# The same instructions in another order: token tiles and expert tiles interleaved anew on all five engines

## The chip, the cores and the metric

The kernel runs on one core of one Trainium2 chip. The metric is the device time of one execution in microseconds, from the program's first to its last work on that core; lower is better.

## The reference, cut to what matters

2,048 tokens (32 sequences of 64) with 256 features pass through two layers. The first is self-attention and cross-attention with a gated MLP, in which each token takes the weights of one of two experts: `vm` picks them by the token's type and that of the next token.

```python
vm = expert_mask(token_type_ids)[..., None]
x = rms_norm(hidden_states, ln_in_w)
mixed = jnp.where(vm, x @ v_qkv, x @ l_qkv)        # 256 -> 3*256
q, k, v = ...                                      # 16 heads of 16, rotary on q and k
ctx = sdpa(q, k, v, causal=True)
hidden_states = residual + jnp.where(vm, ctx @ v_dense, ctx @ l_dense)
ci = rms_norm(hidden_states, ln_post_cross_w)
cctx = sdpa(heads(ci @ cq_w), ck, cv, causal=False)   # 16 heads of 8, keys from the context
hidden_states = hidden_states + cctx @ cdense_w
mi = rms_norm(hidden_states, ln_post_attn_w)
v_out = silu(mi @ v_gate) * (mi @ v_up) @ v_down   # 256 -> 688 -> 256; l_out alike
hidden_states = hidden_states + jnp.where(vm, v_out, l_out)
```

The second layer projects the context to a memory, attends to it, gates the result with a sigmoid, adds it and normalizes:

```python
memory_proj = memory @ W_mem.T
attn = softmax(hidden @ memory_proj.T / sqrt(256))
fused = hidden + sigmoid([hidden, attn @ memory_proj] @ W_gate + b_gate) * (attn @ memory_proj)
out = rmsnorm(fused) * norm_w
```

## The kernel before

Tokens are cut into 16 tiles of 128 (two sequences each). Products in which accuracy matters are done as three products of a high and a low part in fp32r: a `hi` copy by ScalarE, a `lo` residual by VectorE. So each weight passes through a raw buffer (`load_w` on SyncE's queue, four buffers), `wsplit` on ScalarE (hi) and `wsplit` on VectorE (lo), which counts the semaphore `wsplit_lo`.

Experts: a token needs one expert's weights only. VectorE ranks the tokens by expert (`rank`, `rank2`, `rank3` for the QKV products of tiles 4 to 15, `rank4` to `rank6` for the MLP). GpSimd scatters rows to DRAM by these slots (`x_sort`, twelve indirect DMAs, and later `sort` for the MLP's input), SyncE reads the sorted rows back (`q_in`, `m_in`), TensorE works on tiles of one expert each (`q_T`, `q_qk`, `q_v` for QKV, `miT`, `gu0` to `gu2`, `hT0`, `hT1`, `down` for the MLP), the results are stored sorted (`q_st`, `m_out`) and gathered back by token (`get`, `h3_in`). The first four tiles go through QKV unsorted, with both experts.

A token tile's chain is: `rope`, `qkT` (transposes of q and k), `score_a` and `score` (32-row products), VectorE's maximum and subtraction, ScalarE's exponential, `probT` (transposes of the probabilities), `pv`, `ctxT`, `dense`, `h1T`, `cproj`, then the cross-attention with `cscore_a`, `cscore`, `cprobT`, `cpv`, `cctxT`, `cdense`. The tiles alternate between two sets of buffers (tile number modulo 2), each with three banks of PSUM; the experts' tiles share two further banks. The last stage (`mem`, `h3T`, `hw`, `mscore`, `attnT`, `mctx`, `gate`, `fuse`, `fin`, `store`) is the second layer.

The order is written out by hand: `ORDER` holds for each of ten stretches (W0 to W7, MID, L1) and each engine a string of steps `name:index`, and each engine's program emits its steps in that order. The names of the stretches have no meaning for the chip; an engine runs its list from end to end.

```python
def run(who, eng, steps):
    for tag, order in ORDER:
        for name, i in [s.split(":") for s in order.get(who, "").split()]:
            if name in steps:
                steps[name](*divmod(int(i), TILES))
```

Between engines semaphores alone keep order: a step waits for what it reads and for the buffer it writes. So a step that waits holds up every later step of its engine. On SyncE a step is a DMA issue with its waits, for example:

```python
def load_raw(k):
    if k >= NSTAGE:
        sp.wait_ge(S["wsplit_lo"], k - NSTAGE + 1)
def q_in(n, t):
    s = index(n, t)
    if s >= N_BOTH:
        sp.wait_ge(S["sx"], 16 * N_SORT)      # all twelve sorts have landed
```

Lines in the profile: 1423 to 1425 the three products of a split product, 1461 `q_T`, 1515 the score products, 1542 `probT` and `cprobT`, 1556 `pv` and `cpv`, 1591 `h1T`, 1645 `miT`, 1669 and 1672 `gu`, 1683 `hT`, 1712 and 1714 `mem`, 1725 `h3T`. VectorE: 1058 the start of `rank`, 1054 the end of `rank3`, 1084 and 1090 `wsplit`, 1120 `q_out`, 1158 and 1160 the softmax's maximum and subtraction, 1188 the end of `dense`. ScalarE: 801 and 834 the exponentials of self- and cross-attention. SyncE: 624 `q_in`, 684 to 689 the six DMAs of `load_wb`.

Of the kernel before, what the change touches and what calls it, by code (L numbers as in the profile page):

```python
# [92 lines left out]
def xattn_kernel(nc, d, out):  # L93
    ctx = ExitStack()
    with ctx:
# [270 lines left out]
        def landed(k):  # L366
# [21 lines left out]
                    q_sq:0 wsplit:0 q_T:0 q_sq:1 wsplit:1 wsplit:2 wsplit:3 wsplit:4 q_T:1 q_T:2 wsplit:5 q_out:0 rope:0
                    q_sq:2 q_out:2 qkT:0 qkT:1 q_out:4 score:0 score:1 probT:0 probT:1 q_T:3 rope:1 q_sq:3 q_out:6 ctxT:0
                    q_sq:4 q_T:4 ctxT:1 q_sq:5 q_out:8 q_T:5 h1T:0 wsplit:6 h1T:1 dense:0 dense:1 cproj:0 cproj:1 q_sq:6  # L390
                    q_sq:7 q_T:6 q_out:9 cscore:0 q_T:7 cscore:1 cprobT:0 q_out:10 wsplit:7 wsplit:8 wsplit:9 cprobT:1
# [1418 lines left out]
```

## Time and profile before

| | us |
|---|---|
| median of 3 timed runs | 465.4 |
| lowest and highest | 463.79 and 465.65 |
| span of the profiled execution, first to last instruction | 474.5 |
| TensorE busy in it | 413.4 (87%) |
| VectorE busy | 353.4 (74%) |
| ScalarE busy | 246.2 (52%) |
| GpSimd busy | 130.4 (27%) |

The profiled execution is a separate one; its span is the time that is known of it, and it is 9.1 us above the median of the timed runs. Times in the rows below count from its first instruction. Busy shares overlap, since the engines run side by side; a busy TensorE is a modelled figure, as its matmuls are pipelined.

### The profile page before, as it was taken

To read this page: it belongs to the slowest core of one execution; us is meant where nothing else is said; L and a number is where in the kernel's file an instruction comes from. 1 tells how busy PE (TensorE), PEld (TensorE's weight loads), DVE (VectorE), ACT (ScalarE), POOL (GpSimd) and SP (SyncE) were. 2 spreads that over 40 slices of the span, in tenths; PEclk is the share of its full clock that TensorE was granted. 3 is DMA by queue.
4 is the path that set the end of the run, shared out by engine and by line. 5 is a ranking of instruction groups with operands and counts; after the bars stand their busy time and mean duration, and the time that the engine had idled before them with its cause. 6 is when DMAs were issued, how large, how long until landed. Compare 5 with 4: busy or idle time off the path is not lost. (4 is left out here: it accounts for less than half of the span.)

```text
span 474.5 us, 10882 instructions
## 1 busy us (share of the span) xinstructions
PE 413.4 (87%) x3844; PEld 329.4 (69%) x3844; DVE 353.4 (74%) x810; ACT 246.2 (52%) x707; POOL 130.4 (27%) x246
## 2 busy tenths in 40 slices
...
DMA packets 27458, 39.44 MB, mean 83 GB/s; under 512 B 3984, under 2 KB 21520, under 8 KB 27408
## 3 DMA queue, kind: packets, MB, share of 16 engines
...
## 5 line engine op out<-in xcount | busy, mean ns | idle before, releaser
L1158 DVE TENSOR_REDUCE mx<-xyz 128x8 f32<-128x512 f32 x64 | 43.7, 682 | 13.6 <-PE xyz L1515 12.1
L1542 PE MATMUL xyz<-cst,E 128*128 128x128 f32 x256 | 37.0, 282 | 12.5 <-ACT E L834 7.2
L1160 DVE TENSOR_TENSOR E<-xyz,mx 128x512 f32<-128x512 f32 x64 | 44.2, 691 | 2.2
L1542 PEld LDWEIGHTS xyz<-cst,E 128*128 128x128 f32 x256 | 28.4, 142 | 20.7 <-ACT E L834 11.9
L870 ACT ACTIVATE th<-b_ps,mrh 128x256 f32<-128x256 f32 (+1 forms) x45 | 20.1, 449 | 42.2 <-PE b_ps L1672 42.1
L1515 PE MATMUL xyz<-kT,qT 32*64 32x128 f32 (+1 forms) x768 | 35.1, 317 | 4.6 <-PE xyz L1515 4.0
L1669 PE MATMUL b_ps<-w_gu_hi,ms_hi 128*128 (+2 forms) x90 | 36.6, 407 | 1.9 <-DVE hid L1244 1.6
L1556 PEld LDWEIGHTS xyz<-vb,kT 128*64 128x64 f32 x1024 | 33.2, 143 | 5.3 <-issue 4.8
L1556 PE MATMUL xyz<-vb,kT 128*64 128x18 f32 (+1 forms) x1024 | 35.0, 223 | 1.2 <-DVE kT L1210 0.5
L1669 PE MATMUL b_ps<-w_gu_lo,ms_hi 128*128 (+2 forms) x90 | 33.4, 371 | 0.0
L261 POOL TENSOR_TENSOR qk<-E 128x256 f32<-128x256 f32 x16 | 14.0, 877 | 65.9 <-DVE E L1140 65.7
L1515 PEld LDWEIGHTS xyz<-kT,qT 32*64 32x64 f32 x768 | 19.1, 130 | 17.7 <-PE xyz L1515 9.5
L1383 POOL TENSOR_TENSOR mvar<-mss,pow_eps 128x1 f32<-128x1 f32 x17 | 3.2, 189 | 94.1 <-ACT m_sqr L850 88.7
L1423 PE MATMUL b_ps<-w_qkv_hi,xs_hi 128*128 (+2 forms) x68 | 25.5, 376 | 2.9 <-DVE xs_lo L1099 2.3
L801 ACT ACTIVATE E<-E 128x512 f32<-128x512 f32 x32 | 19.9, 629 | 15.7 <-DVE E L1160 14.2
L1423 PE MATMUL b_ps<-w_down_hi,hidT_hi 128*128 (+1 forms) x90 | 26.6, 295 | 0.2 <-DVE hidT_lo L1254 0.2
L1236 DVE SCALAR_TENSOR_TENSOR th<-th,b_ps 128x256 f32<-128x256 f32 (+1 forms) x45 | 17.4, 386 | 11.6 <-ACT th L870 11.1
L1672 PE MATMUL b_ps<-w_gu_hi,ms_lo 128*128 (+2 forms) x90 | 26.0, 370 | 0.0
...
L1424 PE MATMUL b_ps<-w_down_lo,hidT_hi 128*128 (+1 forms) x90 | 25.1, 279 | 0.0
L1425 PE MATMUL b_ps<-w_down_hi,hidT_lo 128*128 (+1 forms) x90 | 25.1, 279 | 0.0
L834 ACT ACTIVATE E<-E,rstd 128x512 f32<-128x512 f32 x32 | 22.0, 715 | 5.6 <-DVE E L1160 5.4
...
## 6 DMA issues: line engine op xcount, KB each, us to landing
...
xm<-h_rows SPq DMA_DIRECT2D x17, 128.0 KB, 2.0
h_rows<-xm SPq DMA_DIRECT2D x17, 128.0 KB, 2.2
...
out_dram<-over_gu_lo SPq DMA_DIRECT2D x16, 128.0 KB
xq<-x_rows SPq DMA_DIRECT2D x13, 128.0 KB, 2.5
...
ctxT_a<-in_ctxT_dram SPq DMA_DIRECT2D x8, 128.0 KB, 3.0
```

The costliest lines, as they stand in the source:

```text
L834: act.activation(E[t][:, b * 512:(b + 1) * 512], E[t][:, b * 512:(b + 1) * 512], ACT.Exp, scale=rstd[:, 1, t:t + 1]).then_inc(S["cexp"], 1)
L870: act.activation(th[i % 2][:, 0:w], m_banks(m)[j % 2][:, 0:w], ACT.Tanh, scale=mrh[:, m % 2:m % 2 + 1]).then_inc(S["th_ready"], 1)
L1158: dve.tensor_reduce(mx[:, t, heads], s, AX.X, ALU.max).then_inc(max_ready, 1)
L1160: dve.tensor_tensor(E[t][:, b * 512:(b + 1) * 512].rearrange("p (h k) -> p h k", k=SEQ), s, mx[:, t, heads].unsqueeze(2).to_broadcast([P, ...
L1423: pe.matmul(o, sh, mh, start=start, stop=False)
L1424: pe.matmul(o, sh, ml, start=False, stop=False)
L1425: return pe.matmul(o, sl, mh, start=False, stop=stop)
L1515: last = pe.matmul(xy[t][q, hp, o:o + w], qT[t][rows, c, q], kT[t][rows, (2 * c + b) * w:(2 * c + b + 1) * w], start=not masked, stop=True ...
L1542: last = pe.transpose(xy[t][:, a // 4, (a % 4) * P:(a % 4 + 1) * P], E[t][:, a * P:(a + 1) * P], ident)
L1556: last = pe.matmul(yz[t][q, a, 0:2 * (hd + 1)], pT[t][:, k, q], vb[t][:, b, a, :, HD - hd:HD + 1], start=True, stop=True)
L1669: pe.matmul(o, ms[m % 2][0][:, c, :], weights(s, c), start=(c == 0 and s == 0), stop=False)
L1672: last = pe.matmul(o, ms[m % 2][1][:, c, :], weights(0, c), start=False, stop=(c == HC - 1))
```

## The change

Only `ORDER` differs. Every engine emits the same steps, in another sequence. Cut to the stretches that matter most (old lines `-`, new lines `+`):

```diff
 ("W0", dict(
   sp
-    load_types:0 load_ln:0 load_id:0 q_in:0 q_in:1 load_cst:0 load_w:0 load_w:1 load_w:2 load_w:3
-    load_xs:2 q_in:2 load_ca:0 load_zero:0 load_w:4 load_w:5 load_xs:3 q_in:3 load_xs:1 load_wa:0 load_w:7
-    q_in:4 q_in:5 q_in:6 load_w:6 load_w:9 load_x:0
+    load_cst:0 load_types:0 load_id:0 load_w:0 load_ln:0 load_w:1 q_in:0 q_in:1 load_w:2 load_w:3
+    q_in:2 load_xs:2 load_xs:3 load_xs:1 load_zero:0 q_in:3 load_wa:0 load_w:4 load_x:0 load_w:5
+    load_w:7 load_w:6 load_w:9 load_ca:0 load_wb:0 q_in:4 q_in:5
   dve
-    route_t:0 pos:0 q_T:0 wsplit:0 wsplit:1 rank:0 table:0 wsplit:2 wsplit:3 q_out:0 rank2:0 q_T:1 rank3:0
-    q_out:1 rope:0 q_T:2 q_out:2 q_out:3 rope:1 qkT:0 qkT:1 q_out:4 score:0 score:1 q_out:5 probT:0
-    probT:1 q_T:3 pv:0 rank4:0 wsplit:4 pv:1 wsplit:5 q_out:6 ctxT:0 q_out:7 q_T:4 ctxT:1 q_out:8 rank5:0
+    route_t:0 pos:0 rank:0 q_T:0 table:0 wsplit:0 wsplit:1 wsplit:2 wsplit:3 rank2:0 q_T:1 rank3:0
+    q_out:0 q_out:1 rope:0 q_out:2 q_T:2 q_out:3 rope:1 qkT:0 wsplit:4 qkT:1 score:0 q_out:4 wsplit:5
+    q_out:5 probT:0 score:1 q_T:3 pv:0 rank4:0 probT:1 q_out:6 ctxT:0 q_out:7 pv:1 q_T:4 ctxT:1
...
   pool
-    q_sq:0 q_sq:1 x_sort:4 x_sort:5 x_sort:6 rope:0 x_sort:7 rope:1 q_sq:2 x_sort:8 x_sort:9 x_sort:10
-    x_sort:11 x_sort:12 x_sort:13 x_sort:14 x_sort:15 q_sq:3 q_sq:4 q_sq:5 q_sq:6 dense:0 dense:1
+    q_sq:0 q_sq:1 x_sort:4 x_sort:5 x_sort:6 rope:0 x_sort:7 x_sort:8 rope:1 q_sq:2 x_sort:9 x_sort:10
+    x_sort:11 q_sq:3 x_sort:12 x_sort:13 x_sort:14 x_sort:15 q_sq:4 q_sq:5 dense:0 q_sq:6 dense:1
   pe
-    q_T:0 table:0 rank:0 q_T:1 q_v:0 q_qk:0 q_v:1 q_T:2 q_qk:1 q_qk:2 q_v:2 q_v:3 q_qk:3 q_qk:4 q_v:4
-    qkT:0 qkT:1 score_a:0 score_a:1 score:0 score:1 q_v:5 q_qk:5 probT:0 probT:1 q_T:3 pv:0 q_qk:6 pv:1
-    ctxT:0 q_v:6 q_qk:7 q_v:7 ctxT:1 q_T:4 q_v:8 q_qk:8 q_T:5 dense:0 dense:1 q_v:9 h1T:0 h1T:1 cproj:0
+    rank:0 q_T:0 q_T:1 table:0 q_qk:0 q_v:0 q_v:1 q_T:2 q_qk:1 q_qk:2 q_v:2 q_qk:3 q_v:3 q_v:4 q_qk:4
+    qkT:0 score_a:0 qkT:1 score:0 score_a:1 q_qk:5 score:1 q_v:5 probT:0 q_T:3 pv:0 probT:1 q_qk:6
+    q_v:6 ctxT:0 q_qk:7 pv:1 q_v:7 dense:0 q_T:4 ctxT:1 q_v:8 dense:1 h1T:0 q_T:5 h1T:1 q_v:9 q_qk:8
...
 ("W1", dict(
   pe
-    cscore_a:2 q_T:16 cscore_a:3 cscore:2 cscore:3 q_v:20 q_qk:20 cprobT:2 cprobT:3 cpv:2 cpv:3 fold:0
-    cctxT:2 cctxT:3 cdense:2
+    q_T:16 cscore_a:2 cscore:2 h1T:3 q_qk:20 q_v:20 cproj:3 cscore_a:3 cscore:3 cprobT:2 fold:0
+    cprobT:3 cpv:2 cpv:3 cctxT:2 cdense:2 miT:0
...
 ("W2", dict(
   pe
-    pv:5 hT0:0 hT1:0 ctxT:4 ctxT:5 down:0 dense:4 dense:5 h1T:4 h1T:5 miT:1 cproj:4 cproj:5 cscore_a:4
+    hT0:0 pv:4 pv:5 hT1:0 ctxT:4 down:0 miT:1 dense:4 ctxT:5 gu0:1 gu1:1 h1T:4 dense:5 gu2:1 cproj:4
+    hT0:1 cscore_a:4 cscore:4 h1T:5 hT1:1 cproj:5 cscore_a:5 cscore:5 cprobT:4 down:1 miT:2 cpv:4
...
 ("W3", dict(
   pe
-    pv:7 miT:3 ctxT:6 ctxT:7 down:2 dense:6 dense:7 h1T:6 gu0:3 h1T:7 cproj:6 cproj:7 cscore_a:6
-    cscore_a:7 cscore:6 cscore:7 gu1:3 gu2:3 cprobT:6 cprobT:7 hT0:3 hT1:3 cpv:6 cpv:7 down:3 cctxT:6
+    pv:6 pv:7 miT:3 ctxT:6 down:2 ctxT:7 dense:6 dense:7 h1T:6 gu0:3 h1T:7 cproj:6 cproj:7 cscore_a:6
+    cscore:6 cscore_a:7 gu1:3 cscore:7 gu2:3 cprobT:6 cprobT:7 hT0:3 hT1:3 cpv:6 cpv:7 down:3 cctxT:6
...
 ("W4", dict(
   sp
-    m_in:4 m_out:2 m_in:5 load_x:8 load_ca:8 m_out:3
+    load_x:8 m_out:1 m_out:2 m_in:4 load_cb:0 m_out:3
   pe
-    hT1:4 ctxT:8 ctxT:9 down:4 dense:8 dense:9 miT:5 h1T:8 h1T:9 cproj:8 cproj:9 cscore_a:8 cscore:8
-    cscore_a:9 gu0:5 cscore:9 gu1:5 gu2:5 cprobT:8 cprobT:9 hT0:5 hT1:5 cpv:8 cpv:9 cctxT:8 down:5 qkT:10
+    hT0:4 hT1:4 ctxT:8 ctxT:9 down:4 dense:8 dense:9 h1T:8 miT:5 cproj:8 h1T:9 cscore_a:8 cscore:8
+    cproj:9 gu0:5 gu1:5 cscore_a:9 cscore:9 gu2:5 hT0:5 cprobT:8 cprobT:9 hT1:5 cpv:8 cpv:9 down:5
...
 ("W5", dict(
   pe
-    cproj:11 cscore_a:10 cscore_a:11 cscore:10 cscore:11 gu1:7 gu2:7 cprobT:10 cprobT:11 hT0:7 hT1:7
+    cscore_a:10 h1T:11 cscore:10 cproj:11 gu0:7 cscore_a:11 cscore:11 gu1:7 cprobT:10 cprobT:11 gu2:7
...
 ("W6", dict(
   dve
-    hT1:8 ctxT:12 ctxT:13 down:8 dense:12 dense:13 miT:9 cscore:12 cscore:13 gu0:9 gu1:9 cprobT:12
-    cprobT:13 gu2:9 hT0:9 rope:14 hT1:9 cpv:12 cpv:13 rope:15 cdense:12 cdense:13
+    ctxT:12 hT0:8 hT1:8 dense:12 ctxT:13 dense:13 down:8 miT:9 cscore:12 cscore:13 gu0:9 gu1:9
+    cprobT:12 rope:14 cprobT:13 gu2:9 cpv:12 hT0:9 cpv:13 hT1:9 rope:15 down:9 miT:10
   pe
-    probT:12 probT:13 hT0:8 pv:12 pv:13 hT1:8 ctxT:12 ctxT:13 down:8 dense:12 dense:13 miT:9 h1T:12 h1T:13
-    cproj:12 cproj:13 cscore_a:12 cscore_a:13 cscore:12 cscore:13 gu0:9 gu1:9 cprobT:12 cprobT:13 gu2:9
-    hT0:9 cpv:12 cpv:13 hT1:9 down:9 cctxT:12 cctxT:13 miT:10 cdense:12 cdense:13
+    probT:12 probT:13 pv:12 pv:13 hT0:8 ctxT:12 ctxT:13 hT1:8 dense:12 down:8 h1T:12 dense:13 cproj:12
+    miT:9 h1T:13 cscore_a:12 cscore:12 cproj:13 cscore_a:13 cscore:13 gu0:9 gu1:9 cprobT:12 gu2:9
+    hT0:9 cprobT:13 cpv:12 cpv:13 cctxT:12 hT1:9 down:9 miT:10 cdense:12 cctxT:13 qkT:14
...
 ("MID", dict(
   pe
-    gu0:16 gu1:16 down:15 gu2:16 hT0:16 hT1:16 down:16 mem:1 mem:2 mem:3 mem:4 mem:5 mem:6 mem:7
+    hT1:15 gu0:16 gu1:16 down:15 gu2:16 hT0:16 hT1:16 down:16 mem:1 mem:2 mem:3 mem:4 mem:5 h3T:0
+    mscore:0
 ("L1", dict(
   pe
-    h3T:0 h3T:1 mscore:0 mscore:1 h3T:2 attnT:0 h3T:3 mscore:2 attnT:1 mctx:0 mscore:3 h3T:4 mctx:1 gate:0
+    h3T:1 mscore:1 mem:6 h3T:2 mem:7 attnT:0 mscore:2 h3T:3 mctx:0 h3T:4 attnT:1 mscore:3 h3T:5 gate:0
...
```

`load_wb:0` stood in W1's list and `load_cb:0` in W7's. ScalarE's lists change in the same way; the last products of L1 on TensorE remain `gate:12` to `gate:15`.

## Rows read from the trace of the kernel before

**Rows 1.** The page: engines' busy time, costliest groups, DMA issues.
```profile
PE 413.4 (87%) x3844; PEld 329.4 (69%) x3844; DVE 353.4 (74%) x810; ACT 246.2 (52%) x707; POOL 130.4 (27%) x246
...
L1158 DVE TENSOR_REDUCE mx<-xyz 128x8 f32<-128x512 f32 x64 | 43.7, 682 | 13.6 <-PE xyz L1515 12.1
...
L1160 DVE TENSOR_TENSOR E<-xyz,mx 128x512 f32<-128x512 f32 x64 | 44.2, 691 | 2.2
...
xq<-x_rows SPq DMA_DIRECT2D x13, 128.0 KB, 2.5
```
**Rows 2.** Stretches: their length, busy time by engine, clock, DMA share, GB/s.
```profile
31.00:44.00 13.00, 6.98 (x78) 4.73 (x74) 7.03 (x12) 3.78 (x7) 7.70 (x8) 0.86 0.27 93
...
424.00:465.70 41.70, 41.61 (x228) 31.88 (x228) 29.38 (x94) 25.50 (x113) 16.22 (x31) 1.00 0.18 58
...
40.90:50.30 9.40, 7.56 (x70) 5.75 (x71) 6.76 (x15) 3.80 (x10) 1.28 (x3) 0.50 0.31 96
...
130.00:368.00 238.00, 217.52 (x2393) 174.77 (x2394) 193.61 (x418) 126.05 (x352) 52.93 (x97) 1.00 0.16 50
```
**Rows 3.** TensorE's waits: waiting line, releaser: us, times, longest.
```profile
PE xyz L1542 <- ACT E L834: 7.2, 14, 1.4
...
PE xyz L1591 <- DVE h L1188: 3.3, 5, 0.9
```
**Rows 4.** Timeline of VectorE, 9 to 23 us: start, us, instruction, idle before.
```profile
11.92 0.22 DVE L1058 COPY tally<-b_ps 128x64 f32<-128x64 f32 x1
...
14.67 1.94 DVE L1084 SCALAR_TENSOR_TENSOR w_qkv_lo<-raw,ln,w_qkv_hi 128x768 fp32r<-128x768 f32 x2
...
21.60 0.17 DVE L1054 TENSOR_TENSOR slot_q<-rk 128x12 int32<-128x12 f32 x1
```
**Rows 5.** Timeline of SyncE's queue, 16 to 73 us.
```profile
42.28 4.52 SPq L624 DMA_DIRECT2D xq<-x_rows  x3
...
70.08 0.43 SPq L684 DMA_DIRECT2D w_mem<-in_W_mem_dram  x1
...
72.71 0.43 SPq L689 DMA_DIRECT2D w_norm<-in_w_norm_dram  x1
```
**Rows 6.** Timeline of VectorE, 26 to 62 us.
```profile
42.31 0.75 DVE L1120 SCALAR_TENSOR_TENSOR qkv<-b_ps,q_part,qkv 128x512 f32<-128x512 f32 x1 [2.38 <-remote]
...
51.44 0.68 DVE L1090 TENSOR_TENSOR w_dense_lo<-raw,w_dense_hi 128x512 fp32r<-128x512 f32 x1
```
**Rows 7.** Timeline of TensorE: the first product with sorted rows, `q_T:4`.
```profile
55.07 0.41 PE L1461 MATMUL b_ps<-cst,xq 128*128 128x128 f32 x2
```
**Rows 8.** Timeline of TensorE, 119 to 330 us: waits by place, and score products.
```profile
122.00 1.88 PE L1542 MATMUL xyz<-cst,E 128*128 128x128 f32 x12 [1.39 <-ACT E L834]
...
153.78 0.44 PE L1591 MATMUL xyz<-cst,h 128*128 128x128 f32 x2 [0.88 <-DVE h L1188]
...
200.88 1.88 PE L1542 MATMUL xyz<-cst,E 128*128 128x128 f32 x12 [1.11 <-ACT E L834]
...
233.20 0.44 PE L1591 MATMUL xyz<-cst,h 128*128 128x128 f32 x2 [0.66 <-DVE h L1188]
...
280.38 1.88 PE L1542 MATMUL xyz<-cst,E 128*128 128x128 f32 x12 [1.11 <-ACT E L834]
...
311.67 0.44 PE L1591 MATMUL xyz<-cst,h 128*128 128x128 f32 x2 [0.66 <-DVE h L1188]
...
313.22 1.85 PE L1515 MATMUL xyz<-kT,qT 32*64 32x256 f32 x32
...
319.60 0.66 PE L1542 MATMUL xyz<-cst,E 128*128 128x128 f32 x4 [0.66 <-ACT E L834]
...
320.86 0.66 PE L1542 MATMUL xyz<-cst,E 128*128 128x128 f32 x4 [0.60 <-ACT E L834]
```
**Rows 9.** Timeline of TensorE, 403 to 426 us: `mem:6` and `h3T:0`.
```profile
410.29 0.38 PE L1712 MATMUL b_ps<-cst,over_w 128*128 128x128 f32 x2
...
414.01 0.44 PE L1725 MATMUL xyz<-cst,over_gu_hi 128*128 128x128 f32 x2 [2.22 <-DMA over_gu_hi<-h_rows,slot_i]
```

More of the change, by code:

```diff
@@ L387, in xattn_kernel @@
+                    load_w:7 load_w:6 load_w:9 load_ca:0 load_wb:0 q_in:4 q_in:5""",
                 act="""
[L388 to L391, printed above, removed]
@@ L408, in xattn_kernel @@
+                    cprobT:1 q_qk:11 cpv:0 q_v:11 cpv:1 cctxT:0 q_T:8 qkT:2 cdense:0 q_v:12 q_qk:12""",
             )),
@@ L474, in xattn_kernel @@
                 sp="""
-                    m_in:4 m_out:2 m_in:5 load_x:8 load_ca:8 m_out:3""",
+                    load_x:8 m_out:1 m_out:2 m_in:4 load_cb:0 m_out:3""",
                 act="""
-                    qkT:8 m_sq:4 miT:4 qkT:9 rope:8 rope:9 score:8 gu0:4 score:9 gu1:4 probT:8 m_sq:5 gu2:4 probT:9 hT0:4
-                    hT1:4 ctxT:8 ctxT:9 miT:5 h1T:8 h1T:9 cproj:8 cproj:9 dense:8 dense:9 gu0:5 cscore:8 gu1:5 gu2:5
-                    cscore:9 cprobT:8 cprobT:9 hT0:5""",
+                    cctxT:7 miT:4 qkT:8 rope:8 gu0:4 qkT:9 rope:9 gu1:4 score:8 score:9 probT:8 probT:9 gu2:4 hT0:4
@@ L493, in xattn_kernel @@
                 sp="""
-                    m_in:6 m_out:4 load_x:10 m_in:7 load_ca:10 m_out:5 m_out:6""",
+                    m_in:5 m_in:6 m_out:4 load_ca:10 load_x:10 m_in:7 m_out:5""",
                 act="""
-                    m_sq:6 hT1:5 rope:10 cctxT:8 rope:11 cctxT:9 qkT:10 miT:6 qkT:11 gu0:6 m_sq:7 score:10 gu1:6 score:11
-                    probT:10 probT:11 gu2:6 hT0:6 hT1:6 ctxT:10 ctxT:11 h1T:10 miT:7 m_sq:8 cproj:10 dense:10 dense:11
-                    h1T:11 gu0:7 cproj:11 gu1:7 gu2:7 cscore:10 cscore:11 cprobT:10 cprobT:11 hT0:7 hT1:7 rope:12 cctxT:10
@@ L504, in xattn_kernel @@
                 pool="""
[L505 removed]
+                    sort:7 rope:10 rope:11 m_sq:6 sort:8 dense:10 sort:9 m_sq:7 get:12 dense:11 get:13 rope:12""",
                 pe="""
[L507 to L508 removed]
@@ L538, in xattn_kernel @@
+                    gu2:10 ctxT:14 m_sq:12 hT0:10 hT1:10 ctxT:15 h1T:14 miT:11 cproj:14 gu0:11 h1T:15 dense:14
+                    cproj:15 dense:15 cscore:14 gu1:11 cscore:15 gu2:11 cprobT:14 cprobT:15 hT0:11 cctxT:14 hT1:11
+                    cctxT:15""",
                 dve="""
-                    qkT:14 qkT:15 down:9 miT:10 score:14 gu0:10 score:15 gu1:10 probT:14 probT:15 gu2:10 pv:14 pv:15
-                    hT0:10 hT1:10 ctxT:14 ctxT:15 dense:14 dense:15 miT:11 down:10 cscore:14 gu0:11 cscore:15 gu1:11
```

222 lines of the change are left out of this document (114 added, 108 removed).

## The prediction, made before the result was known

> **What bounds the kernel now.** I read the page first. TensorE is busy for 413.4 of 474.5 us, VectorE for 353.4, ScalarE for 246.2, and no other engine comes near [rows 1]. All instructions stay, so their work stays, and a new sequence can only change the 61.1 us in which TensorE does nothing, and the clock at which it runs. The second view is therefore the table by stretches, read for span minus TensorE's busy time [rows 2]. From 424.0 to 465.7 us that is 0.1 us of 41.7, so the memory stage has nothing to give until its last product. The tail behind that product, the 8.8 us from 465.7 to the end of the span, runs through VectorE, ScalarE, GpSimd and the stores. In 130 to 368 us, the six windows W2 to W7 in which a pair of token tiles and a pair of expert tiles run together, 238.0 minus 217.5 leaves 20.5 us, about 3.4 a window. In 31 to 44 us, the first attention, 13.0 minus 7.0 leaves 6.0 us. The third view, TensorE's waits, tells what ends them: 7.2 us in 14 waits are the transposes of the cross-attention's probabilities (line 1542) waiting for ScalarE's exponentials, 3.3 us in 5 the transpose of the residual (line 1591) waiting for VectorE's routed add [rows 3]. Each of these is a chain from one TensorE step through VectorE and ScalarE to the next TensorE step of the same tile, with too little other TensorE work put between. This is what a sequence decides.
>
> **The reference for the sum.** Durations below are those of the profiled execution, whose span is 474.5 us. The three timed runs have a median of 465.4, 9.1 less. The profile holds a stretch that a timed run need not have: from 40.9 to 50.3 us the granted clock is 0.50, the lower level of 1.2 GHz [rows 2], right after a pause in which VectorE and SyncE both go on only at 42.3 [rows 5, 6]. So I add up differences in the profile's microseconds and take them from 465.4. If clock and pause come again, the new span is the same difference below 474.5.
>
> **The change part by part.** No instruction is added or removed. What each move is worth:
>
> *The start.* In the kernel before, VectorE does the first ranking (`rank:0`, from 11.92 us) between the second and the third residual of the QKV weights; those two come at 14.67 and end at 16.61, and the slots of the sort are ready at 21.77 [rows 4]. Now the constants are loaded first and the ranking runs before any weight has landed. That can free VectorE by at most the 2.7 us from 11.92 to 14.67; nothing if the weights' arrival holds the residuals anyway. The row at 14.67 has no wait ahead of it, so VectorE was late there and not the weight, which speaks for a gain; but the products that follow go back and forth between TensorE, ScalarE and VectorE over single buffers, so I take less than half, −1.0, bounds 0 and −2.7. The sorts move up with it, but what waits for them, `q_T:4`, is asked for at 55.07 only [rows 7], so an earlier sort by itself is worth nothing. GpSimd now has `q_sq:3` among its sorts: if ScalarE's square is late, the last four sorts queue behind it, with the same 12 us of slack.
>
> *The first attention.* Tile 0 now runs ahead of tile 1: `score_a:0`, then `qkT:1`, `score:0`, `score_a:1`, `q_qk:5`, `score:1`, `q_v:5`, where before both tiles did each step in turn. More independent products stand between one tile's scores and its transposes. Of 6.0 us idle I take −1.0, because the pause is not explained by the order: VectorE's row at 42.31 waits for a product that had been issued long before. Bounds 0 and −6.0.
>
> *W1 into W2.* `cprobT:2` waits 1.39 us at 122.00 [rows 8]. `q_qk:20`, `q_v:20`, `cproj:3`, `cscore_a:3`, `cscore:3` now stand between `cscore:2` and it, where only `cscore:3` and the two products stood; four score steps of one pair take 1.85 us together [rows 8], 0.46 each, so the cover grows by about 1.4. `cprobT:3` behind it then has less. −1.0, bounds 0 and −1.4.
>
> *W2 to W7.* One window followed in both orders, W6. Before: `h1T:13` stands two short steps behind `dense:13` and waits 0.66; `cprobT:13` waits 0.66 and 0.60, because its exponentials end a chain that starts with `cscore:12` and passes through VectorE's softmax, per tile two maxima of 682 ns and two subtractions of 691 ns, so 2.75 us a tile and 5.5 for both [rows 1, 8]. Now `cproj:12` and `miT:9` stand behind `dense:13`, `cproj:13` and `cscore_a:13` follow `cscore:12`, so that VectorE starts on tile 12 about 1 us earlier against TensorE, and `gu2:9` and `hT0:9` stand between `cprobT:12` and `cprobT:13`. What is late next is `gu2:9`, which needs `gu0:9` from VectorE, queued behind both softmaxes: it takes back some 0.4. Net −1.5 of the 1.92 named. Elsewhere the same pattern: the 1.11 us at 200.88 (W3) gets one step of 0.46 more, so −0.5; the 1.11 at 280.38 (W5) gets `cproj:11` and `gu0:7` more, so −1.1; the 0.88 at 153.78 (W2) gets five steps between `dense:5` and `h1T:5`, and the 0.66 at 233.20 (W4) `cproj:8` more, so −0.9 and −0.6 [rows 8]. With 0 for W7 that is −4.6. The smaller waits of the same two lines I set against VectorE, which is busy for 193.6 of the 238 us [rows 2] and where some of what TensorE no longer waits will be waited for: −4.5. Bounds: all of rows 3, −10.5, and on the other side +3.3, as if the second of them came twice.
>
> *The loads.* `load_cb` moves from W7 to W4 and `load_x`, `load_ca` and the expert tiles' loads change places. DMA is used to 0.16 there [rows 2], so the transfers are hidden; I followed each `m_in` from its sort and found it some microseconds ahead of its `miT`. 0.
>
> *The end.* `mem:6` and `mem:7` (1.5 us from 410.29 to 411.79) now stand behind `h3T:0`; before, they filled a hole that lasts to 414.01 anyway [rows 9]. They must go into later holes; where there is none they add to a stage that has no idle time. +0.5, bounds 0 and +1.5. The last four gates and what follows them are as before, so the tail stays.
>
> Sum: −1.0 −1.0 −1.0 −4.5 +0.5 = −7.0, so 465.4 − 7.0 = 458.4 us.
>
> A rule of the Trainium skill speaks against all this: by its page Perfetto Trace Analysis, section Per-instruction lifecycle, ScalarE, VectorE and GpSimd are strict first-in first-out, so a step put early holds back all behind it. The row at 42.31 agrees: VectorE's instruction there waits 2.38 us [rows 6], and all that follows it in VectorE's order stood still for as long.
>
> **The rivals.** *The waits only move.* VectorE is the next bound, and a tile run ahead on TensorE meets the other tile's softmax in VectorE's queue. Then W2 to W7 give 0 to −2 and the rest −0 to −2 with +1 at the end: 463 to 467.5. For it: 193.6 of 238 us. Against it: VectorE still has 44 us free there.
>
> *Slower: the sorted rows come late.* SyncE's queue now has `load_w:9`, `load_ca:0` and the six DMAs of `load_wb` ahead of `q_in:4`. `load_w:9` waits for VectorE's `wsplit:5`, which ended at 52.1 before [rows 6], when SyncE had issued `q_in:4` since 42.28 [rows 5]. The six issues take 3.1 us (70.08 to 73.14 [rows 5]), with the other two some 4. If `wsplit:5` came at 52.1 again, `q_in:4` would be issued at 56.1 and land near 59 (2.5 us to landing [rows 1]), some 4 to 8 us behind TensorE's demand, and an idle TensorE there may bring the low clock again: half of 9.4 us, 4.7. That gives 458.4 + 8 + 4.7 = 471.1, with 469 to 473 around it. It decides once `wsplit:5` ends later than about 48.5 us (55.07 − 4 − 2.5). Against it: `wsplit:5` now stands ahead of the step at 42.31, before `probT:0`, and should end by 40.
>
> *Pause and low clock go too.* If the timed runs do have them and the tighter first attention avoids them, 4.7 us for the clock and up to 5 more of the pause come on top: 446 to 452. For it: the fall follows the sparse stretch 31 to 44. Against it: the timed runs are 9.1 us shorter than the profile already. By the Trainium skill, page TensorE: Matmul & The Clock Gate, section on HAM oscillation, an engine left idle between bursts falls to the lower rate and needs sustained work to leave it; by that rule the denser order keeps the upper one.
>
> **How the numbers follow.** The forecast (452 to 463) gets 0.50: the waits are named and the order addresses them, but most windows I followed only in part. The waits only move 0.17, late rows 0.15, pause and clock 0.18. Faster by over 0.5% (2.3 us, about what a measurement of this kernel can tell from no change) is 0.50 + 0.18 = 0.68, within it 0.17, slower 0.15. The range leaves out the slow case and the lower end of the last one: 449 to 467.5.
>
> **What would show it.** In the profile after: TensorE's busy time near 410 and its waits of rows 3 down from 10.5 us to under 6; windows W2 to W7 of about 38.9 instead of 39.7 us; `wsplit:5` before 42 and `q_in:4` issued within 5 us of it; `h3T:0` waiting longer than the 2.2 us of 414.01 [rows 9]. The prediction is wrong if the cross-attention's waits persist with VectorE as the releaser, if `q_T:4` waits for a DMA, or if the difference sits outside these places.

## The result, and the profile after

The new order is slower: 469.8 us, median of 4 runs, beside 464.6 of 4 runs of before, a ratio of 1.0118 [1.0082, 1.0154]. Measured again beside 29 runs of before it was 1.0120 [1.0085, 1.0156]. Forecast were 458.4 us and a range that ended at 467.5. In this document the ratios leave out single executions more than 1.5% above the fastest of their kernel, and the medians count all.

The profiled execution took 467.32 us, with a span of 465.5. It is the fastest of the four, so its rows hold less than the whole loss. Its page, engines' busy time and the costliest group:

```profile
PE 414.5 (89%) x3844; PEld 329.4 (71%) x3844; DVE 356.3 (77%) x810; ACT 246.4 (53%) x707; POOL 134.2 (29%) x246
...
L1161 DVE TENSOR_REDUCE mx<-xyz 128x8 f32<-128x512 f32 x64 | 43.8, 684 | 7.9 <-PE xyz L1518 7.5
```

Line numbers differ by kernel: L1161 is L1158 of [rows 1], at the same price; the score products are L1515 in [rows 8], L1518 in after and L1513 in other kernels of the study, the transposes of the probabilities L1542, L1545 and L1540, those of the residual L1591, L1594 and L1589. TensorE's busy time against [rows 1] says little by itself, because that execution ran 9.4 us at half clock [rows 2]. So the kernel before was profiled again (`e0_before_again` below): span 462.1, 3.4 us less than that of after, where the runs lie 5.2 to 5.6 us apart. Its rows stand beside those of after from here on. Stretches of after (length, busy time and count by engine, clock, DMA share, GB/s): W2 to W7, the memory products up to the hand-over, the memory stage:

```profile
125.40:359.90 234.50, 220.71 (x2393) 174.87 (x2391) 194.70 (x417) 126.13 (x352) 54.06 (x97) 1.00 0.17 51
359.60:402.20 42.60, 39.92 (x256) 34.47 (x254) 22.14 (x52) 15.57 (x39) 5.74 (x14) 1.00 0.12 38
405.20:456.70 51.50, 50.54 (x284) 39.53 (x284) 31.57 (x103) 33.08 (x136) 23.09 (x38) 0.97 0.22 69
```

The same of before, second profile:

```profile
126.80:359.30 232.50, 218.22 (x2393) 175.40 (x2394) 193.17 (x418) 125.62 (x352) 52.72 (x96) 0.99 0.16 51
359.00:402.80 43.80, 41.07 (x268) 35.87 (x266) 22.08 (x52) 17.92 (x43) 7.07 (x16) 1.00 0.11 37
404.00:453.20 49.20, 47.78 (x272) 37.01 (x272) 31.96 (x103) 30.89 (x130) 22.46 (x38) 1.00 0.22 67
```

W2 to W7 hold 2393 products in each. Span minus busy time is 14.3 us here and 13.8 in after; [rows 2] had 20.5. So the idle time that I meant to remove was one third an accident of that one execution, and of the rest the new order took 0.5. TensorE's busy time meanwhile grew from 218.2 to 220.7, although it is the profile of before that has some half clock in this stretch (near 127 to 131 us) and after has none. More than all of the growth is in the score products, of both attentions. Their rows alone, in after and in before, second profile:

```profile
125.40:359.90 234.50, 31.29 (x576) 14.94 (x576) 1.00 0.17 51
...
126.80:359.30 232.50, 27.03 (x576) 14.89 (x576) 0.99 0.16 51
```

The first profile of before has 27.1 us for them. TensorE's waits (line waiting, releaser: us, times, longest) in that stretch of after:

```profile
PE xyz L1545 <- ACT E L837: 2.2, 4, 0.7
PE xyz L1518 <- ACT qT L831: 1.5, 4, 0.4
PE xyz L1545 <- ACT E L804: 1.4, 2, 0.7
PE xyz L1602 <- ACT qT L827: 1.4, 3, 0.9
...
PE xyz L1594 <- DVE h L1191: 0.4, 1, 0.4
```

and of before, second profile:

```profile
PE xyz L1540 <- ACT E L832: 5.3, 12, 1.1
PE xyz L1589 <- DVE h L1186: 3.1, 4, 0.9
...
PE xyz L1540 <- ACT E L799: 0.3, 2, 0.2
```

The two waits of [rows 3] fell from 8.4 to 2.6 us, as forecast. In their place stand waits for ScalarE's copies of the queries and of the residual (L1518, L1602) and more for the self-attention's exponentials (L804, 1.4 for 0.3). TensorE's idle time without those two went from 5.9 to 11.2 us (14.3 - 8.4 and 13.8 - 2.6). The other change is in the steps themselves. In W6 of after TensorE does the cross scores of tile 12 and, behind `cproj:13`, those of tile 13:

```profile
303.85 1.41 PE L1518 MATMUL xyz<-kT,qT 32*64 32x256 f32 x16
305.19 0.71 PE L1602 MATMUL xyz<-qT,w_cq 128*128 128x128 f32 x4
306.26 1.41 PE L1518 MATMUL xyz<-kT,qT 32*64 32x256 f32 x16 [0.37 <-ACT qT L831]
```

That is 2.82 us for what took 1.85 side by side in before [rows 8]. The hand-over, from the last memory product to the memory stage, in after:

```profile
401.62 0.61 PE L1717 MATMUL xyz<-over_w,w_memT 128*128 128x128 f32 x4
405.20 0.44 PE L1728 MATMUL xyz<-cst,over_gu_hi 128*128 128x128 f32 x2 [2.97 <-DMA over_gu_hi<-h_rows,slot_i]
406.12 0.23 PE L1752 MATMUL xyz<-block_h,ident_h 128*128 128x128 bf16 x1 [0.47 <-ACT late L900]
406.19 0.96 PE L1757 MATMUL xyz<-late 128*128 128x128 f32 x4
...
408.05 0.29 PE L1752 MATMUL xyz<-block_h,ident_h 128*128 128x128 bf16 x1 [0.47 <-ACT late L900]
```

and in before, second profile:

```profile
402.24 0.61 PE L1712 MATMUL b_ps<-over_w,w_memT 128*128 128x128 f32 x4
404.01 0.44 PE L1723 MATMUL xyz<-cst,over_gu_hi 128*128 128x128 f32 x2 [1.16 <-DMA over_gu_hi<-h_rows,slot_i]
405.30 0.44 PE L1723 MATMUL xyz<-cst,over_gu_hi 128*128 128x128 f32 x2 [0.85 <-DMA over_gu_hi<-h_rows,slot_i]
...
405.63 0.66 PE L1752 MATMUL xyz<-late 128*128 128x128 f32 x4
```

In after `h3T:0` waits 2.97 us instead of 1.16 (in [rows 9] 2.22), and `mscore:0` and `mscore:1` each wait 0.47 for ScalarE's copy of the step right ahead of them. In before there is a second wait of 0.85 for the gathered rows, at `h3T:1`, which after does not have. So the waits named here come to 3.9 us in after and 2.0 in before. The products behind them are longer in after (four of L1757 0.96, of L1752 0.66): the clock has fallen.

### The profile page after: what moved, and what is told of

The parts are those of the page before. It is cut to its first block, busy times and chain, and to the rows that moved or that the text cites. A ratio compares the mean times of both kernels' runs of the same rounds, so it can differ in the third digit from the quotient of the medians.

```text
span 465.5 us, 10879 instructions
## 1 busy us (share of the span) xinstructions
PE 414.5 (89%) x3844; PEld 329.4 (71%) x3844; DVE 356.3 (77%) x810; ACT 246.4 (53%) x707; POOL 134.2 (29%) x246
## 4 chain that ended last, share of the span: by engine, by line
PE 62%; DVE 20%; ACT 7%; issue 6%; POOL 3%; DMA 2%; POOLq 0%; SPq 0%; DVEq 0%; ACTq 0%
PE xyz L1518 7%; PE b_ps L1672 6%; PE b_ps L1426 5%; PE xyz L1559 5%; PE b_ps L1428 4%; PE b_ps L1427 4%; DVE mx L1161 4%; DVE E L1163 3%; PE b_ps L1675 3%; PE xyz L1545 3%; PE xyz L1776 2%; PE xyz L1774 2%; PE xyz L1602 2%; PE xyz L1426 2%; PE xyz L1428 2%
## 5 line engine op out<-in xcount | busy, mean ns | idle before, releaser
L1161 DVE TENSOR_REDUCE mx<-xyz 128x8 f32<-128x512 f32 x64 | 43.8, 684 | 7.9 <-PE xyz L1518 7.5
L1518 PE MATMUL xyz<-kT,qT 32*64 32x128 f32 (+1 forms) x768 | 41.7, 320 | 4.2 <-ACT qT L831 1.8
L1545 PE MATMUL xyz<-cst,E 128*128 128x128 f32 x256 | 36.4, 283 | 7.6 <-ACT E L837 5.2
L1545 PEld LDWEIGHTS xyz<-cst,E 128*128 128x128 f32 x256 | 28.9, 143 | 13.9 <-ACT E L837 8.4
L1559 PEld LDWEIGHTS xyz<-vb,kT 128*64 128x64 f32 x1024 | 31.9, 138 | 5.7 <-issue 5.0
L1518 PEld LDWEIGHTS xyz<-kT,qT 32*64 32x64 f32 x768 | 20.0, 130 | 21.5 <-PE xyz L1518 11.0
L1239 DVE SCALAR_TENSOR_TENSOR th<-th,b_ps 128x256 f32<-128x256 f32 (+1 forms) x45 | 17.4, 388 | 14.3 <-ACT th L873 14.3
L1334 POOL TENSOR_TENSOR var<-ss,pow_eps 128x1 f32<-128x1 f32 x16 | 3.0, 189 | 85.4 <-ACT att L751 85.3
L261 POOL TENSOR_TENSOR qk<-E 128x256 f32<-128x256 f32 x16 | 13.8, 861 | 43.7 <-DVE E L1143 43.6
L819 ACT ACTIVATE vb<-xyz 64x64 f32<-64x64 f32 x64 | 14.3, 223 | 22.4 <-DVE kT L267 21.2
L1408 POOL DMA_INDIRECT over_gu_hi<-h_rows,slot_i x16 | 15.5, 970 | 27.4 <-DMA h_rows<-xm 11.4
```

The costliest lines, as they stand in the source:

```text
L1161: dve.tensor_reduce(mx[:, t, heads], s, AX.X, ALU.max).then_inc(max_ready, 1)
L1518: last = pe.matmul(xy[t][q, hp, o:o + w], qT[t][rows, c, q], kT[t][rows, (2 * c + b) * w:(2 * c + b + 1) * w], start=not masked, stop=True ...
L1545: last = pe.transpose(xy[t][:, a // 4, (a % 4) * P:(a % 4 + 1) * P], E[t][:, a * P:(a + 1) * P], ident)
L1559: last = pe.matmul(yz[t][q, a, 0:2 * (hd + 1)], pT[t][:, k, q], vb[t][:, b, a, :, HD - hd:HD + 1], start=True, stop=True)
```

## The experiments

A hybrid below takes every step once, in one order up to a window and in the other behind it, on all five queues. Ratios are to runs of before on the same chip.

**The kernel before again** (`e0`).

> The kernel before, unchanged, once more: for a profile that stands at the time of its runs, since the first one's span lies 9 us above them. All theories: 462 to 466 us, ratio 1.000. The theory that the pause from 31 to 42 us and the half clock from 40.9 to 50.3 us belong to the order of before expects both again in this profile; the theory that they were an accident of that one execution expects a span near 463 us, W0 shorter by some 9 us, and everything after it as it was.

463.9 us, ratio 0.9996 [0.9966, 1.0027], span 462.1. The time of the first profile was an accident, as the second theory said. Not all of it: a stretch of half clock near 40 us came again (31 to 44 us below, against [rows 2]), with TensorE busy for 11.5 of 13 us instead of 7.0.

```profile
31.00:44.00 13.00, 11.46 (x129) 8.49 (x118) 10.72 (x19) 6.21 (x14) 9.18 (x12) 0.80 0.23 82
```

**Hybrids** (`e1` to `e3`).

```
e1  W0 W1: before | W2 ... L1: after
e2  W0 ... W7: before | MID L1: after
e3  W0 ... W7: after | MID L1: before
```

> The steps of W0 and W1 in the order of before, all later ones in the order of after. Theory A, first windows (the new order loses in W0 and W1 what it loses, some 9 us, and gains 4 in W2 to W7): about 460.5 us, ratio 0.991. Theory B, the hand-over to the memory stage (h3T:0 and mscore:0 put ahead of mem:6 and mem:7, and the stage behind them, lose 9): about 470 us, ratio 1.012, as slow as after. Theory C, both (about +6 in W0 and W1, -4 in W2 to W7, +3 to +4 at the hand-over, as the trace of after suggests): about 464 us, ratio 0.998.

> The steps of W0 to W7 in the order of before, those of MID and L1 in the order of after. Theory A (first windows): 464.6 us, ratio 1.000. Theory B (hand-over to the memory stage): about 473 us, ratio 1.019. Theory C (both): about 468 us, ratio 1.007 to 1.008.

> The steps of W0 to W7 in the order of after, those of MID and L1 in the order of before. Theory A (first windows): about 469.8 us, ratio 1.011, as after. Theory B (hand-over to the memory stage): about 460.5 us, ratio 0.991. Theory C (both): about 466 us, ratio 1.003 to 1.004.

`e2` 1.0050 [1.0021, 1.0078], `e3` 1.0087 [1.0055, 1.0119]: both halves lose. That is theory C in kind, but not in its sizes (1.007 to 1.008, and 1.003 to 1.004). `e1` came to 1.0317 [1.0283, 1.0351], outside all three. Its W1, still in the order of before, took 54.9 us instead of 48, with these waits of TensorE; in `e0` the first is missing there and the second comes to 0.3 us:

```profile
PE xyz L1513 <- ACT qT L826: 2.4, 1, 2.4
PE b_ps L1421 <- ACT qrow L778: 2.1, 1, 2.1
```

I read this as the engines' orders not fitting together at that cut, which no run tests; `e1` then says nothing on W0 and W1.

**Score steps apart or side by side, and the hand-over** (`e4` to `e7`), one edit each, on TensorE alone:

```
e4  before, every pair t, t+1:
-  cscore_a:t cscore_a:t+1 cscore:t cscore:t+1
+  cscore_a:t cscore:t cscore_a:t+1 cscore:t+1
e5  after, every pair (W6 shown):
-  cscore_a:12 cscore:12 cproj:13 cscore_a:13 cscore:13
+  cproj:13 cscore_a:12 cscore_a:13 cscore:12 cscore:13
e6  after:
-  mem:5 h3T:0 mscore:0 h3T:1 mscore:1 mem:6 h3T:2 mem:7
+  mem:5 mem:6 mem:7 h3T:0 h3T:1 mscore:0 mscore:1 h3T:2
e7  before, W2 and W4 to W7 (W5 shown):
-  score_a:10 score:10 gu0:6 score_a:11 score:11
+  gu0:6 score_a:10 score_a:11 score:10 score:11
```

> The kernel before with one edit on TensorE: in every window the four cross-score steps cscore_a:t cscore_a:t+1 cscore:t cscore:t+1 become cscore_a:t cscore:t cscore_a:t+1 cscore:t+1, with nothing else moved. Theory O (overlap: score steps of two tiles run partly at once when they stand side by side and one after the other when they do not; in the profiles four of them side by side take 1.77 us, in the split order about 2.53): 0.76 us in each of the 7 windows that were not split yet, +5.3 us, about 468.8 us, ratio 1.011; TensorE's busy time 415 instead of 410. Theory F (TensorE's work is fixed, and the busy time in the profile only shows how ends are modelled; after loses by the hand-over to the memory stage and the clock): 463.4 us, ratio 1.000, or a little less, since the first tile's softmax starts 0.2 us earlier.

> The kernel after with one edit on TensorE: the four cross-score steps of every pair stand side by side again (cscore_a:t cscore_a:t+1 cscore:t cscore:t+1), at the place of cscore_a:t+1. Theory O (overlap): TensorE's busy time falls by some 5 us; part of it comes back as waits for the exponentials of the first tile, which starts 1 to 3 us later: about 466 us, ratio 1.000 to 1.008. Theory F (fixed work): only the waits come back, 470 to 472 us, ratio 1.012 to 1.016.

> The kernel after with one edit on TensorE: mem:6 and mem:7 stand ahead of h3T:0 again, and mscore:0 behind h3T:1. Theory H (hand-over: of what after loses, 2 to 3 us are the two products that no longer fill the wait for the last rows, and the two waits of 0.47 us for ScalarE's copy): about 467 us, ratio 1.005 to 1.007. Rival (the time is lost elsewhere, and the hole before h3T:0 lasts as long whatever is put into it): 469 to 470 us, ratio 1.012.

> The kernel before with one edit on TensorE: in W2 and W4 to W7 the self-attention's steps too stand side by side for the two tiles (score_a:t score_a:t+1 score:t score:t+1, as they do in W0), where before each tile's two follow each other. Theory O (overlap; side by side the four take 2.59 us, split 3.34): 0.75 us in each of 5 windows, -3.7 us, about 459.7 us, ratio 0.992, if VectorE's later start on the first tile (0.6 us) is covered. Theory F (fixed work): no gain and a later first softmax, 463.4 to 466.4 us, ratio 1.000 to 1.006.

`e4`: 465.5 us, 1.0038 [1.0007, 1.0070], a third of what theory O said and above theory F. The cross scores' group of products (busy us, mean ns, idle before) in before:

```profile
L1513 PE MATMUL xyz<-kT,qT 32*64 32x256 f32 x256 | 15.1, 391 | 0.1
```

In `e4`:

```profile
L1513 PE MATMUL xyz<-kT,qT 32*64 32x256 f32 x256 | 16.7, 400 | 2.0 <-PE xyz L1513 1.2
```

And in after:

```profile
L1518 PE MATMUL xyz<-kT,qT 32*64 32x256 f32 x256 | 20.3, 400 | 3.1 <-ACT qT L831 1.8
```

The edit made 1.6 us of busy time and 1.9 of waits: `cscore:t` waits for a semaphore that `cscore_a:t` raises, and the other tile's step no longer covers it. Some 1.8 us arrive at the end. The cross-attention's waits for the exponentials fall from 7.3 to 6.3 us, since the first tile's scores are done earlier; where the rest went is open. TensorE's whole busy time did not rise to the 415 us of theory O: it is 409.3 beside 410.1 in `e0`, whose profile holds more half clock. After pays 5.2 us of busy time for the same 256 products. There other products stand between the two tiles' steps; in `e4` the four steps stay neighbours and only take turns otherwise (in W1 `q_T:16` stays between the tiles, in W4 `cscore:9` comes ahead of `gu0:5`), so no run prices after's form by itself.

By the Trainium skill, page TensorEngine Tiling (Array Packing), section Tiling Modes, matmuls in different tiles of the array can execute in parallel, and a change of tiling mode drains the engine. The rows above agree as far as they go: the same 32-row products take 15.1 us with a neighbour of their own form and 20.3 with other products between. No run here tells a drain from the wait between the two steps of one tile, which nothing covers when the other tile's step is missing.

`e5`: 490.1 us, 1.0503 [1.0442, 1.0563], and `e7`: 477.4 us, 1.0277 [1.0240, 1.0313]. Both put the four steps side by side, and both are far slower than either theory said. TensorE and VectorE in W5 of `e7`:

```profile
245.72 0.49 PE L1667 MATMUL b_ps<-w_gu_hi,ms_hi 128*128 x1 [1.49 <-DVE xm L1259]
...
247.63 0.61 PE L1524 MATMUL xyz<-causal_h,ident_q 64*128 64x512 bf16 x2
...
250.85 0.69 DVE L1156 TENSOR_REDUCE mx<-xyz 128x8 f32<-128x512 f32 x1 [5.05 <-PE xyz L1513]
```

`score_a:10` now stands behind `gu0:6`, which waits 1.49 us for VectorE; VectorE has the softmax of tile 10 at the head of its queue and stands still for 5.05 us, with the work of the expert tile behind it. In `e5` it is `gu2:5`, which waits for VectorE's `gu0:5`, queued behind the softmax that was made late:

```profile
243.90 0.42 PE L1667 MATMUL b_ps<-w_gu_hi,ms_hi 128*128 x1 [3.44 <-DVE hid L1242]
```

So side by side is worth some tenths of a us a window, and a first tile that is late costs far more: 13.5 us for `e7` (477.4 - 463.9), whose `score_a` moved behind `gu0` in three windows, W5 to W7. By the Trainium skill, page Perfetto Trace Analysis, section Per-instruction lifecycle, VectorE's queue is strictly first-in first-out; the 5.05 us agree, and that rule told against these edits of mine as it had told against the change.

`e6`: 468.3 us, 1.0080 [1.0049, 1.0111], where after has 1.0118 to 1.0120. That is a gain of some 1.8 us, a little less than theory H's 2 to 3, but the intervals overlap; `e16` below is the clear test.

**W4 to W7, W0 to W3, and one hole in W0** (`e8` to `e11`).

```
e8   W0 ... W3: before | W4 ... W7: after | MID L1: before
e9   W0 ... W3: after | W4 ... L1: before
e10  after, W0, TensorE:
-  cprobT:0 cprobT:1 q_qk:11 cpv:0
+  cprobT:0 q_qk:11 cprobT:1 cpv:0
e11  e9 with the edit of e10
```

> W0 to W3 in the order of before, W4 to W7 in that of after, MID and L1 in that of before. Theory P (price of the sequence: the steps of TensorE take longer where the two tiles' score steps do not stand side by side, and what the waits lose the steps take; from the third to the eleventh down step the traces show 153.4 us before and 155.8 after): +2.4 us, about 466 us, ratio 1.005. Theory C (all that W0 to W7 lose is the half clock from 64.5 to 69 us, which only the order of after shows in all its profiles): no loss here, 463.6 us, ratio 1.000. The forecast as I made it (waits go, nothing comes back) would give -3 us, 460.6 us, ratio 0.9935.

> W0 to W3 in the order of after, all later steps in that of before. The kernel with W0 to W7 of after was at 1.0087. Theory P: W4 to W7 take 2.4 us of that, so about 465 us is left, ratio 1.002 to 1.004, with the half clock from 64.5 to 69 us in it. Theory C (the clock, in W0): 467 us, ratio 1.007 to 1.009.

> The kernel after with one edit on TensorE in W0: q_qk:11 stands between cprobT:0 and cprobT:1 instead of behind both. In the trace of after TensorE waits 1.89 us for ScalarE's exponentials at cprobT:1 (65.72), and from 64.5 to 69 us the granted clock is 0.50. Theory C (hole and clock): the wait falls to below 0.3, the clock stays at 1.00, and the run is 2 us shorter than after, about 467.5 us, ratio 1.0075. Rival: TensorE then waits 1.5 us at q_qk:11 for the sums of q_T:7, the low clock comes all the same, and the ratio stays at 1.011 to 1.012.

> The candidate that the other runs point to: W0 to W3 in the order of after, with q_qk:11 between cprobT:0 and cprobT:1, and all later steps in the order of before. From the ratios so far: 1.0019 for W0 to W3 of after, less the 0.004 that the same edit gave in after: 0.998, about 463 us beside 464, a difference too small to tell from none. Theory C (the half clock near 66 us is gone with this edit): a mean granted clock above 0.989 and the ratio below 1.0019. Rival (the clock falls at another place instead, as the profiles of before have it between 38 and 50 us, near 127 and at the end): ratio 1.002.

`e8`: 1.0121 [1.0071, 1.0170], with runs from 466.4 to 475.3 us, above all three expectations. Its profile has two long stretches of half clock (0.57 on the mean), one before the cut and one just behind it. Right behind the cut TensorE also waits 2.71 us for GpSimd (the rotary step of a token tile), a wait that neither order has there, so this hybrid too measures its cut and does not price W4 to W7:

```profile
208.83 0.69 PE L1502 MATMUL xyz<-cst,qk 128*128 128x128 f32 x2 [2.71 <-POOL qk L261]
...
125.00:137.00 12.00, 11.51 (x89) 7.45 (x90) 9.25 (x19) 5.87 (x18) 3.88 (x6) 0.57 0.07 23
207.00:219.00 12.00, 9.39 (x58) 6.26 (x60) 4.23 (x12) 3.66 (x12) 3.39 (x6) 0.57 0.10 33
```

`e9`: 1.0019 [0.9990, 1.0048], as theory P had it. `e10`: 468.3 us, 1.0077 [1.0051, 1.0103]. In after TensorE waits 1.89 us at 65.72 for the exponentials (timeline):

```profile
65.72 1.97 PE L1545 MATMUL xyz<-cst,E 128*128 128x128 f32 x8 [1.89 <-ACT E L837]
```

and the clock is down in the stretch around it:

```profile
64.00:69.00 5.00, 3.28 (x13) 3.00 (x14) 4.81 (x10) 4.31 (x11) 1.45 (x3) 0.66 0.27 92
```

In `e10` it waits 1.80 at `q_qk:11` instead, as the rival said:

```profile
65.62 0.49 PE L1421 MATMUL b_ps<-w_qkv_hi,xs_hi 128*128 x1 [1.80 <-DVE xs_lo L1097]
```

and the clock stays up in this stretch, as theory C said:

```profile
64.00:69.00 5.00, 3.38 (x46) 2.90 (x46) 4.33 (x10) 4.41 (x11) 1.54 (x2) 1.00 0.25 94
```

But the same edit in `e11` brought no gain: 466.1 us, 1.0049 [1.0014, 1.0083], no less than `e9`. The clock then fell elsewhere in its profile. The fall near 66 us belongs to this order of W0: of nine profiles that have it without this edit, eight show one between 65 and 71 us (`e12` does not), of the two with the edit and the eight with W0 of before none. But the edit brings back the clock, not the work, since the hole stays. From 62 to 74 us, in after, `e10` and `e0`:

```profile
62.00:74.00 12.00, 9.05 (x101) 7.78 (x102) 10.11 (x20) 8.19 (x21) 4.99 (x8) 0.86 0.25 87
...
62.00:74.00 12.00, 8.47 (x104) 6.98 (x104) 10.43 (x22) 9.23 (x23) 5.04 (x8) 1.00 0.20 69
...
62.00:74.00 12.00, 10.45 (x98) 8.07 (x90) 11.69 (x22) 8.47 (x17) 4.66 (x10) 1.00 0.56 178
```

What the hole costs after at the end stays open.

**The ladder** (`e12` to `e15`): the order of after up to W3, up to W5, up to W7 and whole, all beside the same 29 runs of before.

> W0 to W3 in the order of after, the rest in that of before, once more beside its neighbours. Theory P (the steps cost more where score steps stand apart, in W4 to W7 above all): ratio 1.002, about 464.5 us. Theory C (the half clock near 66 us in W0): 1.004 to 1.006.

> W0 to W5 in the order of after, the rest in that of before. In the traces W4 and W5 take 58.8 us from the third to the sixth down step in after and 56.5 in before, W6 and W7 76.3 to 76.9 in both. Theory P: all of the loss of W4 to W7 is here, ratio 1.006 to 1.008. Rival (what W4 to W7 lose, they lose at the end of W7, where the experts' last tiles start later): 1.002 to 1.004, as with W0 to W3.

> W0 to W7 in the order of after, MID and L1 in that of before, once more. From its first run: 1.006 to 1.012. If it is no more than 0.002 above the kernel with W0 to W3 of after, W4 to W7 lose nothing and the first ratio was chance.

> The kernel after in whole, beside the same runs of before: 1.010 to 1.014. What it lies above the kernel with W0 to W7 of after is the price of MID and L1: by the run with these two alone 0.005 (0.002 to 0.008).

| order of after up to | ratio | us over before (ratio - 1, by 463.55) |
|---|---|---|
| W3 (`e12`) | 1.0037 [1.0011, 1.0063] | 1.7 |
| W5 (`e13`) | 1.0039 [1.0006, 1.0073] | 1.8 |
| W7 (`e14`) | 1.0063 [1.0031, 1.0095] | 2.9 |
| whole (`e15`) | 1.0120 [1.0085, 1.0156] | 5.6 |

The largest step is the last, 2.6 us for MID and L1; by the ladder alone its intervals overlap too, but `e2` and `e16` show it separately. Theory P's place, W4 and W5, gets 0.1 of the 2.4 us it was to lose; its rival's, W6 and W7, 1.1, and neither step stands clear of the intervals. `e3` and `e9` are the kernels of `e14` and `e12` and came to 1.0087 and 1.0019, so these steps are known to about 1 us only.

The clock has a part in this. In the executions behind the ratios the median of the granted clock is 0.9895 in before, 0.989, 0.987 and 0.9875 in `e12` to `e14`, and 0.981 in `e15`. Among those of before the ones with a lower clock are longer, 461.62 us at 0.996 and 467.34 at 0.981; a line through them all gives 2.6 us for 0.01. By this estimate some 2 of after's 5.6 us go along with a lower clock, and the rest with waits and longer steps. No run holds the clock fixed, so which brings which is not shown.

**The hand-over alone** (`e16`): the kernel before, with the move that `e6` took back.

```
-  mem:5 mem:6 mem:7 h3T:0 h3T:1 mscore:0 mscore:1 h3T:2
+  mem:5 h3T:0 mscore:0 h3T:1 mscore:1 mem:6 h3T:2 mem:7
```

> The kernel before with one edit on TensorE: mem:5 is followed by h3T:0 mscore:0 h3T:1 mscore:1 mem:6 h3T:2 mem:7, as in after, where before had mem:6 mem:7 h3T:0 h3T:1 mscore:0 mscore:1 h3T:2. Theory H (hand-over: the two products, 1.3 us, no longer fill the wait for the last rows; two waits of 0.47 us for ScalarE's copy come; the longer hole brings the half clock more often): 1.3 to 2.5 us, ratio 1.003 to 1.0055. Rival (the loss of MID and L1 is in the rest of the stage's order; the holes behind h3T:0 take the two products in): 1.000 to 1.001.

466.1 us, 1.0052 [1.0025, 1.0080]: theory H, and as much as the whole new order of MID and L1 (`e2`, 1.0050). Its timeline of TensorE has the waits of after:

```profile
401.49 0.44 PE L1723 MATMUL xyz<-cst,over_gu_hi 128*128 128x128 f32 x2 [2.65 <-DMA over_gu_hi<-h_rows,slot_i]
402.40 0.23 PE L1747 MATMUL xyz<-block_h,ident_h 128*128 128x128 bf16 x1 [0.48 <-ACT late L895]
...
404.26 0.29 PE L1747 MATMUL xyz<-block_h,ident_h 128*128 128x128 bf16 x1 [0.48 <-ACT late L895]
```

and a stretch behind `h3T:0` has the low clock, the next one no more:

```profile
403.00:407.00 4.00, 3.52 (x21) 3.13 (x21) 0.58 (x2) 0.79 (x2) 2.22 (x3) 0.60 0.36 117
407.00:411.00 4.00, 3.33 (x26) 2.88 (x26) 1.49 (x6) 2.90 (x12) 1.88 (x2) 1.00 0.10 33
```

That low clock need not be the move's doing. Of the eleven profiles with MID and L1 in the order of before, nine have half clock near the hand-over, eight of them for some 4 us and one for 8; `e0` and `e9` have none. `e4`, for example:

```profile
404.00:408.00 4.00, 3.00 (x16) 2.30 (x14) 0.72 (x4) 1.75 (x6) 3.09 (x4) 0.72 0.40 121
```

With MID and L1 in the order of after all six have it, one for some 4 us and five for 8. So with the new order the fall is longer in most profiles, while `e16`, with 4 us, has no more of it than most profiles of before.

No kernel of the study is faster than before.

## Why the prediction was wrong

*The sum.* Forecast were -7.0 us, measured +5.2 to +5.6. By the places of the ladder, and before rounding, the forecast was -4.4 for W0 to W3 (three terms of -1.0, and -0.9 and -0.5 of W2 and W3), -3.2 for W4 to W7 and +0.5 for the end; measured were +1.7, +1.2 and +2.6. None of the three came. Two steps stand behind this: idle time was counted as won where only the waits named went away, and the work itself was taken as fixed.

*What bounds the kernel.* "All instructions stay, so their work stays, and a new sequence can only change the 61.1 us in which TensorE does nothing": this is the step that failed first. TensorE's work is not fixed. I had the row that shows it in hand, 1.85 us for four score steps, "0.46 each" [rows 8], and read it as a price of each step. It is a price of the four side by side; apart, two of them take 1.41. After's 256 cross-score products cost 5.2 us more busy time than before's, and the score products of W2 to W7 4.3 more (31.3 and 27.0), where I forecast the waits there to give 4.5. `e4` shows that the turn of the score steps alone costs time at the end, 1.8 us with an interval of 0.3 to 3.2, from 1.6 of busy time and 1.9 of waits. How much of after's 5.2 reaches the end no run measures.

*The reference.* I saw that the first profile stood 9.1 us above the runs, and took differences from it. But the idle 20.5 us of W2 to W7 that I priced waits from were 14.3 in the second profile. The waits of [rows 3] are in both; 3.4 us of TensorE's waits on its own scores and one of 1.4 for VectorE were not to be had.

*Start, first attention, W1 into W2: -3.0 forecast.* `e12` and `e9` measure W0 to W3 at +1.7 and +0.9 us, where these terms and those of W2 and W3 were to give -4.4. The early gain is there (up to 62 us TensorE has worked 48.2 us in after, 46.0 in `e0`, and 45.2 in `e2`, which has W0 of before and no half clock so far), and `wsplit:5` and `q_in:4` came as I followed them: VectorE's residual of the dense weights at 32.23, SyncE's first sorted rows at 42.19 (9 us behind it and not within 5, to no harm), `q_T:4` at 46.31 without a wait. From the timelines of VectorE, SyncE and TensorE, which answer to [rows 5 to 7]:

```profile
32.23 0.68 DVE L1093 TENSOR_TENSOR w_dense_lo<-raw,w_dense_hi 128x512 fp32r<-128x512 f32 x1
...
42.19 1.28 SPq L627 DMA_DIRECT2D xq<-x_rows  x3
...
46.31 0.38 PE L1464 MATMUL b_ps<-cst,xq 128*128 128x128 f32 x2
```

So the rival "sorted rows come late" did not happen: slower, but not by it. That the gain is gone by the end of W3 is measured; what ate it is not settled. The hole at 65.72 is the best candidate: from 62 to 74 us TensorE works 9.05 us in after, partly at half clock, and 10.45 in `e0`.

*W2 to W7: -4.5 forecast, bounds -10.5 and +3.3.* In the profiles this stretch takes 234.5 us in after and 232.5 in before, so +2.0; all of W0 to W7 came to +2.9 (`e14`) and +4.0 (`e3`). The waits named fell by 5.8 us, more than my 4.5; 5.3 us of other idle time and 2.5 of busy time came for it. The bound above was right in kind ("as if the second of them came twice"), the value taken from it was not. The rival "the waits only move" had the mechanism, but VectorE was the wrong engine for it: the new waits are in the main for ScalarE's copies and exponentials (L1518, L1602, L804).

*The loads: 0.* Nothing in the rows speaks against it.

*The end: +0.5, bounds 0 and +1.5.* Mis-sized, and with its bound: the move alone costs 2.4 us (`e16`). I let two thirds of the two products' 1.5 us vanish in later holes, and left out that `mscore:0` right behind `h3T:0` waits for ScalarE's copy, 0.47 us twice. That the half clock lasts longer with the new order there, some 8 us in five of six profiles, I did not foresee either; `e16` has 2.4 us of loss without that.

*What was to show it.* TensorE's busy time near 410: 414.5. The waits of [rows 3] below 6 us: 6.2 on the whole span (5.2 and 1.0), just missed. Windows of 38.9 us: 39.1 (234.5 / 6), and 38.75 in the second profile of before. `h3T:0` waiting longer than 2.2: 2.97, and that was the sign of a loss I had priced too low.

*Pause and low clock go too.* They went, and others came. After runs at 1.00 from 31 to 50 us and TensorE works for 11.0 of the 13 us from 31 to 44; but of eight profiles with W0 of before only the two of the kernel itself have the fall near 40 us, so there was little to win, and the new order brings one near 66 us (in `e12` near 40). Half clock stands in every profile of the study, at changing places.
